# A graph layer on one Trainium2 core: the per-head square root moved from ScalarE to GpSimd

## The chip, the core and the metric

The kernel runs on one core of a Trainium2 chip. Five engines work side by side, each through its own queue of instructions, and wait for each other on semaphores: TensorE (PE, with its weight loads as PEld), VectorE (DVE), ScalarE (ACT), GpSimd (POOL) and SyncE (SP, which here only starts transfers). The metric is the device time of one execution in microseconds (us); lower is better. Before the change the median of 3 runs is 1806.3 us (1802.36 to 1808.8).

## The reference

6250 nodes with 256 features, 200000 edges from `src` to `dst`. Every row is normalised; then a gated graph aggregation and a linear attention with 8 heads of 32 features are added to it; then six experts with a choice of two per row follow. The change touches the normalisation inside the attention alone:

```python
def _ln(t, w, b, headc):                       # t: one head of the normalised row, headc = 32
    m = jnp.mean(t, axis=-1, keepdims=True)
    d = t - m
    std = jnp.sqrt(jnp.sum(d * d, axis=-1, keepdims=True) / (headc - 1))
    return w * (d / (std + EPS)) + b           # EPS = 1e-5
...
k = _ln(qkv, kln_weight, kln_bias, headc)
v = _ln(qkv, vln_weight, vln_bias, headc)
kv = jnp.einsum('bhnd,bhne->bhde', k, v) / N
out = jnp.einsum('bhnd,bhde->bhne', qkv, kv)
...
xn = _layernorm(x, axis=-1)
x = x + _L0_gnn_ref(xn, edge_index, ...) + _L0_mix_ref(xn[None], ...)[0]
x = x + _L0_ffn_ref(_layernorm(x, axis=-1)[None], ...)[0]
```

## The kernel before

The kernel has three stages. In the first, up to about 500 us of the span, VectorE sorts the 200000 edge keys by a bitonic network of 18 levels, and the other engines do the work on the node rows beside it. In the second the sorted edges are turned into one-hot matrices and multiplied with the rows, and in the third the experts run. The change lies in the first.

**The sort.** A level consists of passes, one for each bit of the distance; a pass is `exchange` once for each half of the keys, and each of its instructions is a minimum or a maximum of two 128x512 (or 128x320) pieces (L1673), or a `scalar_tensor_tensor` (L1681) in the pass in which signs turn. Distances of 128 and more are reached by turning the keys with TensorE: from level 8 on there are two turns in each level, one ahead of its first pass and one ahead of the pass of bit 6. A turn is a chain: VectorE ends a half, PE transposes it into the PSUM tensor `turned` (L1318), ACT copies the upper side out of it (L1075), and VectorE goes on, with its lower side read from PSUM.

**The front rounds.** 49 blocks of 128 rows are prepared in pairs: 24 rounds of two blocks and a last one of one block, `front_round(u)` on PE and on ACT, `spread(u)` on POOL. ACT normalises the rows (`norm`, L981), PE transposes them (L1241) and takes the head means out, once transposed (L1263) and once not (L1272, `ps_dev`). ACT squares the transposed form (L1000), PE sums the squares per head into `ps_var`, 128x16 (L1281). ACT copies `ps_dev` to `dev` (L1008, which waits for `zed_ready` of the round before), takes the square root of `ps_var` (L1010) and adds 1e-5 (L1012). POOL raises that to the power of -1 (L762, 128x16) and multiplies `dev` by it, head by head, into `zed` (L766, 128x512). At the end of the next round PE sums `zed` times itself (L1250, `sum_z(u - 1)`), which waits for `zed_ready` too. After the last round `finish_front` and a row of POOL instructions from L775 on make the gate and the matrix `kv`.

**What sets the order.** PE and ACT carry turns and rounds in one queue each, and the table says where the rounds stand: round 0 and then rounds 1 to 5 (`FRONT_FIRST`) stand ahead of the first turn of level 8; the pairs of rounds 6 and 7, 8 and 9, 14 and 15, 19 and 20 stand between two turns, as do 21 and 22, and all others stand alone between two turns (`FRONT_AT`, `FRONT_END`). So a turn can't start on PE, nor be copied on ACT, before the rounds ahead of it have been issued there. VectorE has no part in a round and meets it only in a turn; POOL has no part in the sort.

Of the kernel before, what the change touches and what calls it, by code (L numbers as in the profile page):

```python
# [15 lines left out]
ALU = mybir.AluOpType  # L16
ACT = mybir.ActivationFunctionType
# [12 lines left out]
HEADS = 8  # L30
# [208 lines left out]
def gps_layer(nc, a, out, y_table, kept_keys, mixed_rows, token_lists, first_shares):  # L239
    with ExitStack() as ctx:  # L240
# [81 lines left out]
        def early(n):  # L322
            at = used[0]
            used[0] += n
            assert used[0] <= SCRATCH
            return acc_mem[:, at:at + n]
# [25 lines left out]
        hid = early(2 * P)  # L352
        std, std_eps, over_std = (early(2 * HEADS) for _ in range(3))
        diag_sum = early(DIM).rearrange("p (h n) -> p h n", h=HALVES)
# [56 lines left out]
        def in_front(n):  # L411
            at = front_at[0]
            front_at[0] += n
            assert front_at[0] <= GROUP * ROW - P
            return gath_mem[:, at:at + n]
# [8 lines left out]
        minus_half = in_front(BLOCKS)  # L424
        minus_one, head_eps = (in_front(2 * HEADS) for _ in range(2))

# [19 lines left out]
        ps_var = bank(2)[:, 2 * P + BLOCKS:2 * P + BLOCKS + 2 * HEADS]  # L446
# [59 lines left out]
        S = {name: sem(name) for name in names}  # L506
# [10 lines left out]

        N_CONSTS = 21
        SPREAD_LINKS = 1
        N_SMALL = 8  # L520
# [160 lines left out]
        def _(pool):  # L681
# [16 lines left out]
            nc.gpsimd.memset(y_out[:, :, ROW:PART], 0.0).then_inc(S["consts"], 1)  # L698
            nc.gpsimd.memset(minus_one[:, :], -1.0).then_inc(S["consts"], 1)
            nc.gpsimd.memset(zed, 1.0).then_inc(S["consts"], 1)  # L700
            nc.gpsimd.memset(head_mean[:, :], 0.0).then_inc(S["pool_step"], 1)
# [42 lines left out]
            for part, (at, to) in enumerate(X_PARTS):  # L744
                variance, scale, shift = x_mean_var[:, at:to, 1], x_rstd[:, at:to], x_bias[:, at:to]
                links = n + 2 * part
# [7 lines left out]
            def spread(u, tiles, first):  # L754
                links = first + SPREAD_LINKS * u
                heads = tiles * HEADS
                halves = HALVES * tiles
                of, to = (v.rearrange("p k (h c) -> p k h c", c=HEAD_DIM)
                          for v in (dev[:, 0:tiles, :].rearrange("p s (h n) -> p (s h) n", n=P), zed[:, 0:halves, 0:P]))
                by = over_std[:, 0:heads].rearrange("p (k h) -> p k h", k=halves).unsqueeze(3).broadcast_to([P, halves, P // HEAD_DIM, HEAD_DIM])  # L760
                pool.wait_ge(S["var_ready"], 2 * u + 2)
                nc.gpsimd.tensor_tensor(over_std[:, 0:heads], std_eps[:, 0:heads], minus_one[:, 0:heads], ALU.pow).then_inc(S["pool_step"], 1)  # L762
                pool.wait_ge(S["pool_step"], links + 1)

                pool.wait_ge(S["z_summed"], u + 1)
                nc.gpsimd.tensor_tensor(to, of, by, ALU.mult).then_inc(S["zed_ready"], 1)  # L766
# [192 lines left out]
        def _(act):  # L959
# [36 lines left out]
            def front_round(u):  # L996
# [7 lines left out]
                if following:  # L1004
# [4 lines left out]
                act.wait_ge(S["var_ps"], u + 1)  # L1009
                nc.scalar.activation(std[:, 0:tiles * HEADS], ps_var[:, 0:tiles * HEADS], ACT.Sqrt).then_inc(S["var_ready"], 1)  # L1010
                act.wait_ge(S["var_ready"], 2 * u + 1)
                nc.scalar.activation(std_eps[:, 0:tiles * HEADS], std[:, 0:tiles * HEADS], ACT.Identity,  # L1012
                                     bias=head_eps[:, 0:1]).then_inc(S["var_ready"], 1)
                if not isinstance(u, int) or u + 2 <= PAIRS:
# [208 lines left out]
        def _(pe):  # L1223
# [31 lines left out]
            def front_round(u):  # L1255
# [8 lines left out]
                last.then_inc(S["devT_ps"], 1)  # L1264
                pe.wait_ge(S["var_ready"], 2 * u)
                for h in range(HALVES):
# [9 lines left out]
                heads = P // HEAD_DIM  # L1276
# [844 lines left out]
```

## Time and profile before

| | before |
|---|---|
| median of 3 runs | 1806.3 us |
| the profiled execution, its own time | 1806.3 us |
| its span in the trace | 1804.4 us |
| PE busy | 1466.0 us, 81% |
| DVE busy | 1341.6 us, 74% |
| ACT busy | 837.2 us, 46% |
| POOL busy | 665.6 us, 37% |

The profiled execution took 1.9 us more than its span, and its time is the median of the runs. Busy shares are means over three stages with different limits: in the first 40th slices of the span, which are the sort, DVE is at 8 or 9 tenths while PE is mostly at 4 to 7, and afterwards it is the other way round. The slices of the page:

```profile
PE   0357677745479999999999999999999659999996
DVE  8947999899957777777777777777777446676664
ACT  1235343335534555455555555545555225555553
POOL 1574445563411222222122222222222143337787
```

One digit stands for 45 us. The third slice, 90 to 135 us, is the one of the sort in which DVE stands at 4 tenths.

### The profile page before, as it was taken

How to read it: one execution, taken by the hardware profiler on the slowest of the kernel's cores; microseconds unless marked ns; L12 is line 12 of the kernel's file. 1: busy time of each engine (PE TensorE's matmuls, PEld its weight loads, DVE VectorE, ACT ScalarE, POOL GpSimd, SP SyncE). 2: the span in 40 equal slices, each digit the busy share in tenths (PEclk: the TensorE clock that was granted, in tenths of full speed). 3: DMA queues.
4: the chain of work that ended last, by engine and by line, in shares of the span. 5: the costliest groups of instructions: out<-in, count | busy, mean ns of one | idle time of the engine just before them, and what ended most of it. 6: DMA issues, size and time to landing. Idle time of an engine off the chain costs nothing.

```text
span 1804.4 us, 40257 instructions
## 1 busy us (share of the span) xinstructions
PE 1466.0 (81%) x12157; PEld 1358.3 (75%) x12157; DVE 1341.6 (74%) x3893; ACT 837.2 (46%) x2005; POOL 665.6 (37%) x672
## 2 busy tenths in 40 slices
PE   0357677745479999999999999999999659999996
PEld 0347566645468899988989899998999559998885
DVE  8947999899957777777777777777777446676664
ACT  1235343335534555455555555545555225555553
POOL 1574445563411222222122222222222143337787
PEclk9878787757789999999999999999999879999998
DMA  7000000003352101101010101101011054533442
GB/s 183 6 0 1 1 1 1 1 30 117 103 167 53 45 34 44 38 34 45 32 50 32 44 35 38 44 32 44 35 44 38 36 176 138 141 118 101 125 127 77
DMA packets 68021, 108.67 MB, mean 60 GB/s; under 512 B 14164, under 2 KB 47707, under 8 KB 67705
## 3 DMA queue, kind: packets, MB, share of 16 engines
q1 hardware_dynamic: 49720, 56.19, 11.3%
q0 software_dynamic: 18240, 51.74, 8.1%
q8 instruction: 29, 0.48, 0.1%
q14 instruction: 32, 0.26, 0.0%
HBM read 52.41 MB, written 57.47 MB: 61 GB/s over the span
## 4 chain that ended last, share of the span: by engine, by line
PE 49%; issue 19%; DVE 13%; POOL 8%; DMA 8%; ACT 1%; POOLq 1%; DVEq 0%; SPq 0%; ACTq 0%
PE turned L1379 15%; PE front L1379 12%; DVE sort_mem L1673 7%; PE turned L1361 7%; POOL acc_mem L762 5%; DMA token_lists<-feat_mem,list_at 5%; PE turned L1514 3%; PE front L1514 3%; PE front L1534 3%; DVE sort_mem L1781 1%; PE front L1408 1%; POOL base L937 1%; DMA base<-token_lists 1%; PE turned L1507 1%; POOL out_rows L930 1%
## 5 line engine op out<-in xcount | busy, mean ns | idle before, releaser
L1781 DVE TENSOR_TENSOR sort_mem<-lane_bf,sort_mem 128x512 bf16<-128x512 bf16 x1372 | 499.1, 407 | 178.8 <-PE turned L1361 163.4
L1119 ACT ACTIVATE a_ring<-turned 128x512 fp32r<-128x512 f32 (+2 forms) x686 | 371.0, 545 | 426.2 <-PE turned L1361 426.2
L1379 PE MATMUL turned<-y_all,a_ring 128*128 128x258 f32 x2450 | 388.8, 296 | 30.0 <-ACT a_ring L1119 30.0
L1379 PE MATMUL front<-y_all,a_ring 128*128 128x258 f32 x2352 | 378.5, 297 | 0.1
L1379 PEld LDWEIGHTS turned<-y_all,a_ring 128*128 128x128 f32 x2450 | 317.5, 190 | 35.7 <-ACT a_ring L1119 33.0
L1673 DVE TENSOR_TENSOR sort_mem<-sort_mem 128x320 f32<-128x320 f32 (+2 forms) x568 | 329.5, 643 | 3.0
L1379 PEld LDWEIGHTS front<-y_all,a_ring 128*128 128x128 f32 x2352 | 306.2, 190 | 5.5
L1361 PE MATMUL turned<-sort_mem 128*128 128x128 bf16 (+1 forms) x2695 | 258.9, 217 | 10.2 <-DVE sort_mem L1781 9.8
L1361 PEld LDWEIGHTS turned<-sort_mem 128*128 128x128 bf16 x2695 | 147.8, 98 | 49.7 <-DVE sort_mem L1781 16.2
L843 POOL COPY feat_mem<-node_id 128x1 int32 (+1 forms) x49 | 9.0, 183 | 429.8 <-DVE list_at L1890 429.8
L762 POOL TENSOR_TENSOR acc_mem<-acc_mem,gath_mem 128x16 f32<-128x16 f32 (+1 forms) x25 | 99.8, 3990 | 123.8 <-ACT acc_mem L1012 123.8
L2071 DVE COPY acc_mem<-feat_mem 128x1796 f32 x112 | 123.2, 1102 | 22.5 <-issue 22.5
L1318 PE MATMUL turned<-ident,sort_mem 128*128 128x128 f32 x286 | 61.5, 383 | 88.9 <-DVE sort_mem L1673 86.0
L847 POOL DMA_INDIRECT token_lists<-feat_mem,list_at x98 | 103.8, 1059 | 58.3 <-POOL feat_mem L843 41.5
L1318 PEld LDWEIGHTS turned<-ident,sort_mem 128*128 128x128 f32 x286 | 48.9, 199 | 98.0 <-DVE sort_mem L1673 94.9
L2079 DVE TENSOR_TENSOR base<-front,acc_mem 128x256 f32<-128x256 f32 x108 | 45.8, 424 | 102.0 <-PE front L1534 90.7
L1514 PE MATMUL turned<-sort_mem,acc_mem 128*128 128x128 f32 x864 | 116.0, 278 | 1.6 <-ACT sort_mem L1192 1.2
L1514 PE MATMUL front<-sort_mem,acc_mem 128*128 128x128 f32 x864 | 114.1, 275 | 0.0
L1534 PE MATMUL front<-acc_mem,sort_mem 128*128 128x256 f32 x432 | 111.2, 380 | 0.6 <-DVE base L2079 0.6
L1514 PEld LDWEIGHTS turned<-sort_mem,acc_mem 128*128 128x128 f32 x864 | 106.6, 194 | 2.4 <-ACT sort_mem L1192 1.7
L1514 PEld LDWEIGHTS front<-sort_mem,acc_mem 128*128 128x128 f32 x864 | 105.2, 192 | 0.1
L1198 ACT ACTIVATE sort_mem<-turned,acc_mem 128x128 f32<-128x128 f32 x216 | 67.5, 363 | 59.7 <-PE turned L1514 59.7
(254 smaller groups left out, 2182.7 us busy)
## 6 DMA issues: line engine op xcount, KB each, us to landing
base<-token_lists SPq DMA_DIRECT2D x54, 258.0 KB, 2.7
base<-token_lists SPq DMA_DIRECT2D x54, 130.0 KB, 2.1
gated_rows<-tab_mem SPq DMA_DIRECT2D x49, 128.5 KB, 3.1
late_mem<-mixed_rows SPq DMA_DIRECT2D x49, 128.0 KB, 2.0
mixed_rows<-base SPq DMA_DIRECT2D x12, 512.0 KB, 3.9
feat_mem<-in_L_ffn_expert_w SPq DMA_DIRECT2D x18, 256.0 KB, 5.4
base<-in_x SPq DMA_DIRECT2D x1, 3136.0 KB
base<-in_x SPq DMA_DIRECT2D x1, 2352.0 KB
```

Of the source, the lines that this page charges most:

```text
L762: nc.gpsimd.tensor_tensor(over_std[:, 0:heads], std_eps[:, 0:heads], minus_one[:, 0:heads], ALU.pow).then_inc(S["pool_step"], 1)
L847: nc.gpsimd.indirect_dma_start(out=token_lists, out_offset=bass.IndirectOffsetOnAxis(ap=list_at[slot][:, k:k + 1], axis=0), in_=token_row[ ...
L1119: nc.scalar.activation(a_ring[:, k % 2, :, :].rearrange("p s n -> p (s n)")[:, 0:width], ps_a[k % 2][:, 0:width], ACT.Copy).then_inc(S["a_ ...
L1198: nc.scalar.activation(to[:, s % 2, h * P:(h + 1) * P], ps[s % 2][:, h, :], ACT.Relu, bias=wts[:, s % PACK_SLOTS, bias_at + h:bias_at + h ...
L1318: last = nc.tensor.transpose(turned[:, at:at + P], held[:, at:at + P], ident[:, :])
L1361: last = nc.tensor.matmul(ps_a[k % 2][:, at:at + width], hot_dst[:, k % 2, n // 2, :, n % 2], hot_src[:, k % 2, n // 2, 0:width, n % 2], s ...
L1379: last = nc.tensor.matmul(ps_agg[odd], a_ring[:, k % 2, n, :], y_part(t, part), start=(t == 0 and part == 0), stop=(t == BLOCKS - 1 and pa ...
L1514: last = nc.tensor.matmul(ps[s % 2][:, o, :], wts[:, s % PACK_SLOTS, first:first + P], moving[:, s % 2, h * P:(h + 1) * P], start=(h == 0) ...
L1534: last = nc.tensor.matmul(ps_out[s % 2], hid_2[:, s % 2, h * P:(h + 1) * P], wts[:, s % PACK_SLOTS, at:at + DIM], start=(h == 0), stop=(h ...
L1673: nc.vector.tensor_tensor(outs[t], lower, upper, ops[t]).then_inc(sorted_half[half], 1)
L1781: nc.vector.tensor_tensor(hot[:, k % 2, 0:pairs, 0:lanes, :], lane_bf[:, 0:lanes, :].unsqueeze(1).broadcast_to([P, pairs, lanes, 2]), edge ...
L2071: nc.vector.tensor_copy(wts[:, s % PACK_SLOTS, :], flat_packs[:, bass.ds(at, PACK)]).then_inc(S["wts_ready"], 1)
```

## The change

ACT now only copies the variances out of PSUM (one `Copy` in place of `Sqrt` and `Identity` with a bias). POOL takes the root as a power of 0.5, adds 1e-5, and raises to -1 as before: three instructions ahead of its multiplication instead of one, each waiting for the one before. `var_ready` is raised once in a round instead of twice. There is a tile `var` and a constant `half_power`.

```diff
-        std, std_eps, over_std = (early(2 * HEADS) for _ in range(3))
+        var, std, std_eps, over_std = (early(2 * HEADS) for _ in range(4))
...
-        minus_one, head_eps = (in_front(2 * HEADS) for _ in range(2))
+        minus_one, half_power, head_eps = (in_front(2 * HEADS) for _ in range(3))
...
-        N_CONSTS = 21
-        SPREAD_LINKS = 1
+        N_CONSTS = 22
+        SPREAD_LINKS = 3
...
+            nc.gpsimd.memset(half_power[:, :], 0.5).then_inc(S["consts"], 1)
...
-                pool.wait_ge(S["var_ready"], 2 * u + 2)
+                pool.wait_ge(S["var_ready"], u + 1)
+                nc.gpsimd.tensor_tensor(std[:, 0:heads], var[:, 0:heads], half_power[:, 0:heads], ALU.pow).then_inc(S["pool_step"], 1)
+                pool.wait_ge(S["pool_step"], links + 1)
+                nc.gpsimd.tensor_tensor(std_eps[:, 0:heads], std[:, 0:heads], head_eps[:, 0:heads], ALU.add).then_inc(S["pool_step"], 1)
+                pool.wait_ge(S["pool_step"], links + 2)
                 nc.gpsimd.tensor_tensor(over_std[:, 0:heads], std_eps[:, 0:heads], minus_one[:, 0:heads], ALU.pow).then_inc(S["pool_step"], 1)
-                pool.wait_ge(S["pool_step"], links + 1)
+                pool.wait_ge(S["pool_step"], links + 3)
...
-                nc.scalar.activation(std[:, 0:tiles * HEADS], ps_var[:, 0:tiles * HEADS], ACT.Sqrt).then_inc(S["var_ready"], 1)
-                act.wait_ge(S["var_ready"], 2 * u + 1)
-                nc.scalar.activation(std_eps[:, 0:tiles * HEADS], std[:, 0:tiles * HEADS], ACT.Identity,
-                                     bias=head_eps[:, 0:1]).then_inc(S["var_ready"], 1)
+                nc.scalar.activation(var[:, 0:tiles * HEADS], ps_var[:, 0:tiles * HEADS], ACT.Copy).then_inc(S["var_ready"], 1)
...
-                pe.wait_ge(S["var_ready"], 2 * u)
+                pe.wait_ge(S["var_ready"], u)
```

On POOL, in the loop over the rounds, this stood in a row (here `acc_mem` holds the tiles of a round and `gath_mem` the constants):

```order
L762 TENSOR_TENSOR acc_mem<-acc_mem,gath_mem 128x16
L763 REGISTER_ALU
L765 REGISTER_ALU
L766 TENSOR_TENSOR acc_mem<-acc_mem 128x4x128
L768 REGISTER_ALU
L768 COMPARE_AND_BRANCH
```

and this stands there now:

```order
L763 TENSOR_TENSOR acc_mem<-acc_mem,gath_mem 128x16
L764 ISA
L765 TENSOR_TENSOR acc_mem<-acc_mem,gath_mem 128x16
L766 REGISTER_ALU
L767 TENSOR_TENSOR acc_mem<-acc_mem,gath_mem 128x16
L768 REGISTER_ALU
L771 TENSOR_TENSOR acc_mem<-acc_mem 128x4x128
L773 REGISTER_ALU
L773 COMPARE_AND_BRANCH
```

Two instructions of 128x16 are new ahead of the power of -1 (now L767) and of the multiplication (now L771). On ACT, in rounds 1 to 5, this stood from the square on (`front` is PSUM):

```order
L1000 ACTIVATE acc_mem<-front 128x512
L1002 ACTIVATE acc_mem<-front,gath_mem 128x256
L985 REGISTER_ALU
L988 ACTIVATE acc_mem<-front 128x512
L1008 ACTIVATE acc_mem<-front 128x512
L1010 ACTIVATE acc_mem<-front 128x16
L1011 ISA
L1012 ACTIVATE acc_mem<-acc_mem,gath_mem 128x16
```

and this stands there now:

```order
L1005 ACTIVATE acc_mem<-front 128x512
L1007 ACTIVATE acc_mem<-front,gath_mem 128x256
L990 REGISTER_ALU
L993 ACTIVATE acc_mem<-front 128x512
L1013 ACTIVATE acc_mem<-front 128x512
L1015 ACTIVATE acc_mem<-front 128x16
```

One activation of 128x16 is gone from each round, with the wait between the two. The table load that stood ahead of the first `Sqrt` is gone as well.

## Rows read from the trace of the kernel before

**Rows 1.** DVE's waits, 60 to 510 us: waiter, releaser, total, times, longest.
```profile
DVE sort_mem L1681 <- ACT sort_mem L1075: 39.9, 4, 28.2
DVE sort_mem L1673 <- ACT sort_mem L1075: 7.0, 4, 4.1
```

**Rows 2.** Timeline of rounds 3 to 4: start, us, engine, line, tiles, idle before.
```profile
123.14 0.59 ACT L1008 ACTIVATE acc_mem<-front 128x512 f32<-128x512 f32 x1
123.83 0.18 ACT L1010 ACTIVATE acc_mem<-front 128x16 f32<-128x16 f32 x1
124.05 0.31 ACT L1012 ACTIVATE acc_mem<-acc_mem,gath_mem 128x16 f32<-128x16 f32 x1
...
124.43 2.90 POOL L762 TENSOR_TENSOR acc_mem<-acc_mem,gath_mem 128x16 f32<-128x16 f32 x1 [2.20 <-ACT acc_mem L1012]
...
127.49 1.05 POOL L766 TENSOR_TENSOR acc_mem<-acc_mem 128x512 f32<-128x512 f32 x1 [0.16 <-POOL acc_mem L762]
...
129.43 0.59 ACT L1008 ACTIVATE acc_mem<-front 128x512 f32<-128x512 f32 x1
```

**Rows 3.** Timeline, ACT and DVE, from round 1 to the first turn.
```profile
109.69 0.60 ACT L1008 ACTIVATE acc_mem<-front 128x512 f32<-128x512 f32 x1 [32.21 <-POOL acc_mem L766]
...
139.45 1.12 DVE L1681 SCALAR_TENSOR_TENSOR sort_mem<-sort_mem,turned 128x256 f32<-128x256 f32 x2 [28.17 <-ACT sort_mem L1075]
```

**Rows 4.** Groups of POOL, 0 to 380 us: busy us, mean ns, idle before.
```profile
L750 POOL TENSOR_TENSOR tab_mem<-tab_mem,gath_mem 128x21 f32<-128x21 f32 (+1 forms) x2 | 9.0, 4512 | 0.2
L785 POOL TENSOR_TENSOR tab_mem<-tab_mem 128x2 f32<-128x2 f32 x1 | 0.2, 188 | 0.0
```

**Rows 5.** Groups of ACT, 0 to 380 us: the table load ahead of the root.
```profile
L1010 ACT ACT_TABLE_LOAD x1 | 1.3, 1283 | 0.0
```

**Rows 6.** Timeline of POOL, instructions beside DVE's passes; the last belongs to `finish_front`.
```profile
76.94 32.66 POOL L766 TENSOR_TENSOR acc_mem<-acc_mem 128x512 f32<-128x512 f32 x1 [0.16 <-POOL acc_mem L762]
...
153.25 4.84 POOL L766 TENSOR_TENSOR acc_mem<-acc_mem 128x512 f32<-128x512 f32 x1 [0.16 <-POOL acc_mem L762]
...
173.70 3.15 POOL L762 TENSOR_TENSOR acc_mem<-acc_mem,gath_mem 128x16 f32<-128x16 f32 x1 [9.97 <-ACT acc_mem L1012]
...
198.85 7.14 POOL L762 TENSOR_TENSOR acc_mem<-acc_mem,gath_mem 128x16 f32<-128x16 f32 x1 [14.27 <-ACT acc_mem L1012]
...
369.74 6.05 POOL L775 TENSOR_TENSOR tab_mem<-tab_mem 128x49 f32<-128x49 f32 x1 [3.46 <-ACT tab_mem L1035]
```

**Rows 7.** Timeline of rounds 19 and 20 and the turn behind them.
```profile
309.53 8.37 DVE L1673 TENSOR_TENSOR sort_mem<-sort_mem 128x320 f32<-128x320 f32 x17
...
311.24 7.55 POOL L762 TENSOR_TENSOR acc_mem<-acc_mem,gath_mem 128x16 f32<-128x16 f32 x1 [6.51 <-ACT acc_mem L1012]
...
320.09 0.60 ACT L1008 ACTIVATE acc_mem<-front 128x512 f32<-128x512 f32 x1 [3.74 <-POOL acc_mem L766]
...
324.61 0.75 DVE L1681 SCALAR_TENSOR_TENSOR sort_mem<-sort_mem,turned 128x256 f32<-128x256 f32 x2 [6.72 <-ACT sort_mem L1075]
```

**Rows 8.** Timeline, ACT of rounds 7 to 9 and 15, DVE behind their turns.
```profile
158.18 0.60 ACT L1008 ACTIVATE acc_mem<-front 128x512 f32<-128x512 f32 x1 [3.28 <-POOL acc_mem L766]
...
162.53 0.83 DVE L1681 SCALAR_TENSOR_TENSOR sort_mem<-sort_mem,turned 128x256 f32<-128x256 f32 x2 [2.77 <-ACT sort_mem L1075]
...
172.40 0.59 ACT L1008 ACTIVATE acc_mem<-front 128x512 f32<-128x512 f32 x1
...
178.70 0.59 ACT L1008 ACTIVATE acc_mem<-front 128x512 f32<-128x512 f32 x1
...
183.59 0.75 DVE L1681 SCALAR_TENSOR_TENSOR sort_mem<-sort_mem,turned 128x256 f32<-128x256 f32 x2
...
246.69 0.59 ACT L1008 ACTIVATE acc_mem<-front 128x512 f32<-128x512 f32 x1
...
259.06 0.74 DVE L1681 SCALAR_TENSOR_TENSOR sort_mem<-sort_mem,turned 128x256 f32<-128x256 f32 x2
```

**Rows 9.** Timeline, ACT, round 11, which waits for round 10 of POOL.
```profile
211.70 0.59 ACT L1008 ACTIVATE acc_mem<-front 128x512 f32<-128x512 f32 x1
```

## The prediction

> **What bounds the kernel now.** I read the page's slices first: the sort keeps DVE at 8 or 9 tenths for the first 500 us, so what the change costs or saves is what it does to DVE's waits there. Then DVE's waits [rows 1]: nearly all are for ACT's copy out of a turn, 39.9 us in 4 waits and 7.0 us in 4, and one of them alone is 28.2 us. A turn stands in the queues of PE and ACT behind the front rounds, so the next view is the timeline of a round where DVE is idle [rows 2]. From one L1008 to the next it is 129.43 - 123.14 = 6.29 us. POOL is in that loop with slack: its power starts 1.29 us after L1008, takes 2.90, then 0.16 idle and 1.05 for the multiplication, which ends at 128.54; the next L1008 waits for it and starts at 129.43, 0.89 us later. ACT and PE, handing the pair to and fro, set the 6.29.
>
> The last view is POOL's own timeline beside DVE's passes [rows 6]. The same two instructions there often take far longer: the multiplication of round 0 took 32.66 us and held ACT for 32.21 us [rows 3], and a power took 7.14 where 2.90 is its time. Seven of POOL's instructions in this stage are stretched by over 3 us in this way (at 76.94, 153.25, 198.85, 280.93, 295.03, 311.24 and 350.21; the first three stand in rows 6, 311.24 in rows 7), and in each case DVE was issuing minima and maxima back to back. The power at 311.24 ended at 318.79, 0.9 us after DVE's run of 17 ended at 317.90 [rows 7]. Others in the same kind of run passed with little delay, as the power at 173.70 with 3.15 us [rows 6]. I call the first sort held. Which one is held can't be read ahead; about one in three that start in such a run were.
>
> The Trainium skill (SBUF — State Buffer, Who interferes with whom) says that a VectorE instruction with two SBUF inputs contends with a GpSimd instruction that reads SBUF, and that the one issued first blocks the other for its whole length. The trace agrees on who contends. By the rule read for single instructions a hold would be one DVE instruction of about 0.5 us, and three more POOL instructions a round would cost at most that each; the 32.66 us and 7.14 us of rows 6 show holds over whole runs, so the measurement decides and the sum below uses the runs. By the rule alone the terms (b), (c), (f) and (g) below would go, and some 14 us would be left of it.
>
> **The change, part by part.** *ACT.* Each round loses L1012 and the wait ahead of it: POOL started 0.60 us after L1010 did (123.83 to 124.43) [rows 2], and now starts 0.18 us and about 0.07 for the semaphore after it, so 0.94 us after L1008. The table load of 1.28 us ahead of the first root goes too [rows 5]; it stood in round 0, ahead of ACT's wait of 32.21 us, and POOL was then busy until 73.5 with the row roots, so I count it as nothing. *POOL.* A power costs by its columns: 49 columns in two instructions took 9.02 us [rows 4], 0.184 each, and 16 took 2.90 [rows 2], 0.181 each; the exponent was -0.5 in the first and -1 in the second, so I take 2.90 for 0.5 as well. Its bounds are 0.2 us (as a plain operation, if 0.5 has a short way) and 3.15 (a power beside DVE that was not held [rows 6]). The added sum of 16 columns is near the 0.19 us of a multiplication with 2 columns [rows 4]; I take 0.20, between 0.19 and the 1.05 of one with 512. Each link waits 0.16 us as L766 does. The chain is then 2.90 + 0.16 + 0.20 + 0.16 + 2.90 + 0.16 + 1.05 = 7.53 us, where it was 4.11.
>
> *The loop.* L1008 waits for the product of the round before. Start of L1008, plus 0.94, plus 7.53, plus 0.08 to wake ACT, is 8.55 us: POOL now sets the pace, and a round costs 2.26 us more wherever it follows another without room.
>
> *Where there is no room.* (a) Rounds 1 to 5 stand ahead of the first turn with DVE idle. The first L1008 was at 109.69, and DVE went on at 139.45 [rows 3]. Now the fifth is 4 x 8.55 = 34.2 later, at 143.89, and PE's L1250, released by POOL in the same moment, stands ahead of the turn as it did in round 7, where DVE went on 4.35 us after L1008 (158.18 to 162.53) [rows 8]. That is 148.2, a loss of 8.8 us. (b) Round 0: the sum now starts where the held multiplication started, at 76.94. If the sum is held in its place it ends near 108.7 and the rest, 2.90 + 1.05 and links, ends at 113: a loss of 3.3; if the second power is held, 1.1; if the product again, 0. I take 1. (c) Round 6, whose product was held to 158.09 [rows 6]: again 0 to 3.4 by which link is held, I take 1.2. (d) Rounds 8 and 9: L1008 of 9 moves from 178.70 to 172.40 + 8.55 = 180.95 or, with 0.9 us of small delays beside DVE, to 181.8; plus 4.35 DVE goes on at 185.3 to 186.2 instead of 183.59 [rows 8]: 1.7 to 2.6, I take 2. (e) Rounds 14 and 15: 246.69 + 8.55 + 4.35 = 259.6 to 260.5 against 259.06 [rows 8], and round 14 itself comes a little late: 0.5 to 2.5, I take 1.5. (f) Rounds 19 and 20: the first power, held to 318.79, is followed by 0.16 + 0.20 + 0.16 + 2.90 + 0.16 + 1.05 = 4.63 instead of 1.21, so L1008 of round 20, at 320.09, and DVE behind it, which waited 6.72 us already, come 3.4 us later [rows 7]; less 0.1 for the shorter ACT: 3.3. If it isn't held, 0. (g) After the held powers of rounds 10, 17 and 18 (the first ends at 205.99 [rows 6]) the chain now ends 4.6 us later, 210.6, just ahead of the L1008 that waits for it at 211.70 [rows 9]. A second hold in the chain makes it some 3 us late. Three such places at about one third each: 0 to 9, I take 3. (h) Rounds 23, 24 and the end: two chains in a row without room, one of them held, and L775 behind them, itself held for 6.05 us [rows 6] so that part of the delay vanishes in it: 0 to 5, I take 2.
>
> The pairs 21 and 22, and the single rounds not named, have more room behind them than 2.3 us or more than 8.55 us between their L1008, and that hides them; without that cover each would cost 2.3 us. DVE itself is slowed little: I find about 0.9 us where a 512-column product passes through a run, nothing for a power. What comes after the sort starts later by what the sort loses, with no wait of DVE behind it that could take it up, as the waits of rows 1 end with the sort.
>
> The sum is 8.8 + 1 + 1.2 + 2 + 1.5 + 3.3 + 3 + 2 = 22.8 us. The profiled execution took 1806.3 us, 1.9 more than its span, and is the median of the runs, so nothing is to be shifted: 1829 us. With all low ends it is 8.8 + 1.7 + 0.5 = 11, so 1817; with all high ends 8.8 + 3.3 + 3.4 + 2.6 + 2.5 + 3.3 + 9 + 5 = 37.9, so 1844.
>
> **The rivals.** *Room everywhere.* A root on POOL costs nothing if its power of 0.5 is a plain operation, the low bound. The chain is then 4.83 us, 0.94 + 4.83 + 0.08 = 5.85 is below ACT's loop of 6.29 - 0.22 = 6.07, and 5 rounds win 0.2 each: 1805. Against it stands that a power of -0.5 costs as much per column as one of -1.
>
> *Round 0 gets through (faster).* ACT was held 32.21 us by one instruction. If sum, second power and product of round 0 pass between DVE's instructions, L1008 of round 1 starts near 82 instead of 109.69, and rounds 1 to 5 run beside the sort: 82.3 + 4 x 9.5 (8.55 and the small delays) + 4.35 = 124.6 instead of 139.45, a gain of 14.8. With the low ends of (c) to (h), 2.2, that is 1806.3 - 12.6 = 1794. It decides only if nearly all of some 16 POOL instructions between 77 and 120 us escape; one in three didn't, so few of its five rounds would be won. If only round 0 escapes, one round of 8.55 is won and the sum is near 1820, which lies in the range.
>
> *Holds multiply.* Twice as many instructions read SBUF beside DVE's runs. If most chains are held twice, each of some 10 places loses a further 2 to 3 us: 1850. For it speaks that a hold ends when DVE runs dry, so a chain of four can be held again by the next run; against it, that late rounds leave DVE idle, which frees POOL.
>
> By the Trainium skill (ScalarE: Activation LUTs, Table sets: the hidden batching unit) the root is in a set of its own, and the load that goes would be worth about 2.7 us, an estimate from that page. Here the load is 1.28 us and stands ahead of a wait of 32.21, and the page's price would not change it.
>
> **How the numbers follow.** The forecast with its low and high ends 0.80; holds multiply 0.08; room everywhere 0.05; round 0 gets through, all or nearly all, 0.07. About 0.3%, 5.4 us, is what a measurement of this kernel can tell from no change. The range from 1811 to 1846 leaves out the two rivals at or below 1806, the greater part of the one at 1850, and a little at the low end, together under 2 in 10. Faster 0.06, same 0.07, slower 0.87.
>
> **What would show it.** In the trace after: two POOL groups of 128x16 of at least 2.9 us each and one near 0.2; L1008 (now L1013) of rounds 1 to 5 at 8.5 us apart, with ACT and PE waiting for the product (L771) in each; DVE's longest wait near 37 us instead of 28.2; DVE's waits 15 to 25 us longer in all, with new ones of 1 to 4 us at the turns behind rounds 9, 15 and 20; nothing changed after the sort but its start. It is wrong if the power of 0.5 is short, if the long wait of ACT for round 0's product ends far ahead of 109 us, or if the time is lost after 500 us.

## The result, and the profile after

The changed kernel took 1832.5 us, median of 4 runs (1824.58 to 1840.27), against 1806.3 us before (1802.36 to 1808.8): ratio 1.0156, 95% interval 1.0124 to 1.019. In a second set of runs, on another occasion, it was 1827.3 us against 1810.7 us: ratio 1.0093, 1.0061 to 1.0125. The intervals hardly touch, and the runs of one kernel spread by 6 to 21 us: the 21 recorded executions of the changed kernel ahead of that second set lie between 1824.58 and 1845.41 us, with a median of 1834.0. The estimates of the loss are 17 to 28 us, its sign is without doubt. The forecast was 1829 us.

| | before | after |
|---|---|---|
| the profiled execution, its own time | 1806.3 us | 1826.6 us |
| span | 1804.4 us | 1824.9 us |
| sort ends (keys stored from) | 495.70 us | 517.64 us |
| from there to the end | 1308.7 us | 1307.3 us |
| POOL busy | 665.6 us | 729.7 us |
| ACT busy | 837.2 us | 827.0 us |

The sort ends 21.9 us later and nothing is lost behind it. DVE's waits for ACT's copies, 60 to 530 us of the kernel after, in the columns of [rows 1]:

```profile
DVE sort_mem L1683 <- ACT sort_mem L1077: 59.9, 6, 39.9
DVE sort_mem L1675 <- ACT sort_mem L1077: 7.8, 4, 4.1
```

L1683 and L1675 are L1681 and L1673 of before. The waits for ACT's copy out of a turn have grown from 46.9 to 67.7 us, by 20.8, and the longest from 28.2 to 39.9. POOL in rounds 0 to 2 of the kernel after (L763 power of 0.5, L765 sum, L767 power of -1, L771 product):

```profile
73.59 3.26 POOL L763 TENSOR_TENSOR acc_mem<-acc_mem,gath_mem 128x16 f32<-128x16 f32 x1
76.93 31.91 POOL L765 TENSOR_TENSOR acc_mem<-acc_mem,gath_mem 128x16 f32<-128x16 f32 x1
108.92 3.14 POOL L767 TENSOR_TENSOR acc_mem<-acc_mem,gath_mem 128x16 f32<-128x16 f32 x1
112.14 1.05 POOL L771 TENSOR_TENSOR acc_mem<-acc_mem 128x512 f32<-128x512 f32 x1
114.03 2.90 POOL L763 TENSOR_TENSOR acc_mem<-acc_mem,gath_mem 128x16 f32<-128x16 f32 x1 [0.84 <-ACT acc_mem L1015]
117.01 0.22 POOL L765 TENSOR_TENSOR acc_mem<-acc_mem,gath_mem 128x16 f32<-128x16 f32 x1
117.30 2.91 POOL L767 TENSOR_TENSOR acc_mem<-acc_mem,gath_mem 128x16 f32<-128x16 f32 x1
120.29 1.05 POOL L771 TENSOR_TENSOR acc_mem<-acc_mem 128x512 f32<-128x512 f32 x1
122.18 2.90 POOL L763 TENSOR_TENSOR acc_mem<-acc_mem,gath_mem 128x16 f32<-128x16 f32 x1 [0.84 <-ACT acc_mem L1015]
```

In rounds 1 and 2 the chain is what was forecast: 2.90, 0.22, 2.91, 1.05. POOL now idles only 0.84 us in a round, where it was 2.20 [rows 2]: it sets the pace, 122.18 - 114.03 = 8.15 us. In round 0 it was the sum of 16 columns, 0.22 us of work, that was held, for 31.91 us, from the very place where the product was held before [rows 6]. ACT's L1013 (before: L1008) of rounds 1, 2 and 5:

```profile
113.28 0.60 ACT L1013 ACTIVATE acc_mem<-front 128x512 f32<-128x512 f32 x1 [38.21 <-POOL acc_mem L771]
121.43 0.60 ACT L1013 ACTIVATE acc_mem<-front 128x512 f32<-128x512 f32 x1 [1.01 <-POOL acc_mem L771]
...
145.88 0.60 ACT L1013 ACTIVATE acc_mem<-front 128x512 f32<-128x512 f32 x1 [2.40 <-POOL acc_mem L771]
```

The first comes 3.59 us later than before [rows 3], the next four are 8.15 apart, and each waits for POOL. Where the 21.9 us went is read from DVE's instruction behind a turn, after and before. After:

```profile
150.52 1.13 DVE L1683 SCALAR_TENSOR_TENSOR sort_mem<-sort_mem,turned 128x256 f32<-128x256 f32 x2 [39.87 <-ACT sort_mem L1077]
174.40 0.84 DVE L1683 SCALAR_TENSOR_TENSOR sort_mem<-sort_mem,turned 128x256 f32<-128x256 f32 x2 [3.38 <-ACT sort_mem L1077]
198.94 0.75 DVE L1683 SCALAR_TENSOR_TENSOR sort_mem<-sort_mem,turned 128x256 f32<-128x256 f32 x2 [3.34 <-ACT sort_mem L1077]
231.83 1.29 DVE L1675 TENSOR_TENSOR sort_mem<-turned,sort_mem 128x512 f32<-128x512 f32 x2 [1.37 <-ACT sort_mem L1077]
275.96 0.75 DVE L1683 SCALAR_TENSOR_TENSOR sort_mem<-sort_mem,turned 128x256 f32<-128x256 f32 x2 [1.18 <-ACT sort_mem L1077]
344.99 0.75 DVE L1683 SCALAR_TENSOR_TENSOR sort_mem<-sort_mem,turned 128x256 f32<-128x256 f32 x2 [9.92 <-ACT sort_mem L1077]
403.67 1.29 DVE L1675 TENSOR_TENSOR sort_mem<-turned,sort_mem 128x512 f32<-128x512 f32 x2 [4.13 <-ACT sort_mem L1077]
```

The same places before are 139.45, 162.53, 183.59, 259.06 and 324.61 [rows 3, 7, 8], and these two:

```profile
215.04 1.29 DVE L1673 TENSOR_TENSOR sort_mem<-turned,sort_mem 128x512 f32<-128x512 f32 x2 [0.54 <-ACT sort_mem L1075]
381.80 1.29 DVE L1673 TENSOR_TENSOR sort_mem<-turned,sort_mem 128x512 f32<-128x512 f32 x2 [4.13 <-ACT sort_mem L1075]
```

The delay grows to 11.07, 11.87, 15.35, 16.79, 16.90, 20.38 and 21.87 us. These are the places behind rounds 5, 7, 9, 11, 15, 20 and 24. The prediction's terms (a) and (b) end at the first of them, (c) at the second, (d) at the third, (g) for round 10 at the fourth, (e) at the fifth, the rest of (g) and (f) at the sixth, (h) at the seventh.

### The profile page after: what moved, and what is told of

The parts are those of the page before. It is cut to its first block, busy times and chain, and to the rows that moved or that the text cites. A ratio compares the mean times of both kernels' runs of the same rounds, so it can differ in the third digit from the quotient of the medians.

```text
span 1824.9 us, 40304 instructions
## 1 busy us (share of the span) xinstructions
PE 1475.7 (81%) x12157; PEld 1366.7 (75%) x12157; DVE 1342.9 (74%) x3893; ACT 827.0 (45%) x1979; POOL 729.7 (40%) x723
## 4 chain that ended last, share of the span: by engine, by line
PE 52%; issue 16%; DVE 13%; POOL 9%; DMA 7%; ACT 1%; DVEq 1%; POOLq 1%; SPq 0%; ACTq 0%
PE turned L1381 15%; PE front L1381 13%; PE turned L1363 7%; DVE sort_mem L1675 7%; POOL acc_mem L763 4%; DMA token_lists<-feat_mem,list_at 4%; PE turned L1516 4%; PE front L1516 4%; PE front L1536 3%; POOL acc_mem L765 2%; DVE sort_mem L1783 1%; PE front L1410 1%; PE turned L1509 1%; DVE sort_mem L1683 1%; DMA gath_mem<-in_dst 1%
## 5 line engine op out<-in xcount | busy, mean ns | idle before, releaser
L1675 DVE TENSOR_TENSOR sort_mem<-sort_mem 128x320 f32<-128x320 f32 (+2 forms) x568 | 329.6, 642 | 3.0
L763 POOL TENSOR_TENSOR acc_mem<-acc_mem,gath_mem 128x16 f32<-128x16 f32 (+1 forms) x25 | 90.3, 3612 | 79.5 <-ACT acc_mem L1015 79.5
L935 POOL DMA_INDIRECT first_shares<-base x54 | 54.3, 1005 | 106.9 <-DVE base L2085 106.9
```

The source lines that it names most:

```text
L763: nc.gpsimd.tensor_tensor(std[:, 0:heads], var[:, 0:heads], half_power[:, 0:heads], ALU.pow).then_inc(S["pool_step"], 1)
L935: nc.gpsimd.indirect_dma_start(out=to, out_offset=id_of(s), in_=tok[:, s, X2_AT:X2_AT + DIM], in_offset=None, bounds_check=last_row, oob_i ...
L1675: nc.vector.tensor_tensor(outs[t], lower, upper, ops[t]).then_inc(sorted_half[half], 1)
```

## The experiments

The headings give the number of timed executions. The theory had two parts. *Pace:* a POOL chain of over some 5 us sets the pace of rounds that follow each other. *Holds:* a POOL instruction that reads SBUF may be kept out for as long as VectorE's instructions stand back to back, and what was held in round 0 costs 32 us whichever instruction it is. The rivals were that the loss is in the root's move itself (ScalarE's side, other waits) and that the place in time or the kind of instruction makes a hold. A ratio is always to the kernel before as it ran on the same occasion.

**The changed kernel again, 6 executions.** No edit.

> The changed kernel once more, to narrow its ratio and to get a second trace of it. My theory (POOL's chain of 7.3 us sets the pace of rounds that follow each other, and the rest hangs on which POOL instruction is held by VectorE's runs): L1013 of rounds 1 to 5 is 8.15 us apart again to 0.1, and the sum of round 0 is held again near 32 us, since nothing ahead of it varies; the holds of later rounds may sit elsewhere, and the median is 1829 to 1836 with a spread of over 10 us. The rival, that the loss is a fixed one and the spread of the first four runs was chance: all runs within 4 us.

Measured: 1827.3 us (1818.76 to 1831.33), a spread of 12.6 us, so the rival of a fixed loss falls, and the median lies a little under my 1829 to 1836. L1013 is 8.15 us apart again, and the sum of round 0 was held again for 31.91 us. The second trace repeats the first to within 1 us up to 345 us; then one more sum was held, in round 21, and VectorE waited once more, behind round 22:

```profile
353.14 7.35 POOL L765 TENSOR_TENSOR acc_mem<-acc_mem,gath_mem 128x16 f32<-128x16 f32 x1
```

```profile
369.45 1.29 DVE L1675 TENSOR_TENSOR sort_mem<-turned,sort_mem 128x512 f32<-128x512 f32 x2 [7.15 <-ACT sort_mem L1077]
```

That execution's span is 4.5 us longer than the first's. So one kernel's executions can differ by which instructions are held.

**A longer chain on the kernel before, 4 executions.** Root and epsilon stay on ScalarE.

```diff
+                nc.gpsimd.tensor_tensor(spare[:, 0:heads], std_eps[:, 0:heads], minus_one[:, 0:heads], ALU.pow)...
+                pool.wait_ge(S["pool_step"], links + 1)
+                nc.gpsimd.tensor_tensor(spare_2[:, 0:heads], spare[:, 0:heads], head_eps[:, 0:heads], ALU.add)...
+                pool.wait_ge(S["pool_step"], links + 2)
                 nc.gpsimd.tensor_tensor(over_std[:, 0:heads], std_eps[:, 0:heads], minus_one[:, 0:heads], ALU.pow)...
```

> The kernel before, root and epsilon still on ScalarE, but POOL carries one more power and one more sum of 128x16 into spare tiles ahead of its own. My theory: the loss comes from the length of POOL's chain alone; a round in a row now costs 0.37 more than after the change since L1012 is still there, 8.5 us, and the kernel takes 1828 to 1842. The rival, that the root itself, the ScalarE side or the changed waits cost the time: within 4 us of 1806.

Measured: 1834.8 us against 1810.7, ratio 1.0137 (1.0102 to 1.0173). ACT's copy of rounds 1 and 2, whose line is L1012 here, in this kernel's timeline:

```profile
112.98 0.60 ACT L1012 ACTIVATE acc_mem<-front 128x512 f32<-128x512 f32 x1 [36.28 <-POOL acc_mem L770]
121.55 0.60 ACT L1012 ACTIVATE acc_mem<-front 128x512 f32<-128x512 f32 x1 [1.73 <-POOL acc_mem L770]
```

8.57 us apart, where 8.5 was expected. So POOL's longer chain is enough for the loss, with the root still on ScalarE. It lost 24 us where the change lost 17 on the same occasion; in its trace the first powers of rounds 6 and 8 were held as well (8.62 and 8.47 us), and VectorE waited 9.84 and 10.01 us behind rounds 7 and 9, where it waited 3.38 and 3.34 in the changed kernel.

**The change without the power of 0.5, 10 executions.** The root is left out: 1 / (var + 1e-5).

```diff
-                nc.gpsimd.tensor_tensor(std[:, 0:heads], var[:, 0:heads], half_power[:, 0:heads], ALU.pow)...
-                pool.wait_ge(S["pool_step"], links + 1)
-                nc.gpsimd.tensor_tensor(std_eps[:, 0:heads], std[:, 0:heads], head_eps[:, 0:heads], ALU.add)...
+                nc.gpsimd.tensor_tensor(std_eps[:, 0:heads], var[:, 0:heads], head_eps[:, 0:heads], ALU.add)...
```

> The changed kernel without the power of 0.5 (that part of the computation is left out): a sum and a power of -1 ahead of the product, ScalarE with one Copy. My theory: the chain is 0.22 + 0.08 + 2.90 + 0.08 + 1.05 = 4.33 us, below what ScalarE and TensorE need for a round, 6.07, so rounds 1 to 5 are 6.1 us apart and the kernel takes 1800 to 1809, with all the loss gone. The rival, that additional links and their chances of being held cost most of it whatever their length: the sum alone leaves a third or more of the loss, 1814 or more.

Measured: 1805.6 us against 1810.7, ratio 0.9972 (0.9945 to 0.9999). Rounds 3 and 4 of ACT, 6.08 us apart (6.07 expected), with no wait for POOL:

```profile
124.81 0.59 ACT L1011 ACTIVATE acc_mem<-front 128x512 f32<-128x512 f32 x1
130.89 0.59 ACT L1011 ACTIVATE acc_mem<-front 128x512 f32<-128x512 f32 x1
```

One instruction of 2.9 us a round accounts for the loss: with it gone the added sum costs nothing that can be told from the noise, and the rival of links and their holds falls. Round 0 was not freed here either. The hold fell on the power of -1, which began just behind the start of a run of VectorE (six instructions from 73.88 us on):

```profile
73.99 37.29 POOL L765 TENSOR_TENSOR acc_mem<-acc_mem,gath_mem 128x16 f32<-128x16 f32 x1
```

**A probe in round 0, one execution.** Behind the first power of round 0 stand two more instructions into spare tiles.

```diff
+                if probe:
+                    nc.gpsimd.memset(spare[:, :], 0.0)
+                    nc.gpsimd.tensor_scalar(spare_2[:, :], var[:, :], 2.0, None, ALU.mult)
```

> The changed kernel with two more POOL instructions in round 0 alone, at the place where the sum of 128x16 was held for 31.91 us: a memset of 128x32 into a spare tile (it reads nothing), and behind it a tensor_scalar of 128x32 (one SBUF input). If a hold is VectorE keeping GpSimd from reading SBUF, the memset takes under 0.3 us and the tensor_scalar is held to near 109 us. If only instructions with two SBUF inputs are held, the tensor_scalar passes and the sum behind it is held. If the place in time decides and not the instruction, the memset itself is held for some 30 us.

Measured: 1827.0 us. Both probes were of 16 columns, not the 32 that I wrote. POOL's timeline in round 0:

```profile
77.31 0.11 POOL L766 MEMSET acc_mem<- 128x16 f32 x1
77.39 31.90 POOL L767 TENSOR_SCALAR acc_mem<-acc_mem 128x16 f32<-128x16 f32 x1
109.25 0.51 POOL L768 TENSOR_TENSOR acc_mem<-acc_mem,gath_mem 128x16 f32<-128x16 f32 x1
```

The memset, which reads nothing, passed in 0.11 us; the tensor_scalar behind it, with one SBUF input, was held for 31.90. So the place in time alone doesn't hold, and neither two inputs nor the power are needed for it; what sets the memset apart is that it reads nothing. This is one memset in one execution, and some readers pass a run too [rows 6], so it is an indication and no proof. What speaks for it is that in every trace without gaps in which POOL has round 0, the first reader behind round 0's first POOL instruction was held: the product before, the sum after, the power without the root, the tensor_scalar here. The Trainium skill (SBUF — State Buffer, Who interferes with whom) also puts it on reading: a VectorE instruction with two SBUF inputs contends with a GpSimd instruction that reads SBUF, not with one that only writes it. This trace agrees, 0.11 against 31.90 us.

**One power of -0.5, 13 executions.** The epsilon goes inside the root, by ScalarE, and POOL's chain has the length of before.

```diff
-                nc.scalar.activation(var[:, 0:tiles * HEADS], ps_var[:, 0:tiles * HEADS], ACT.Copy)...
+                nc.scalar.activation(var[:, 0:tiles * HEADS], ps_var[:, 0:tiles * HEADS], ACT.Identity, bias=head_eps[:, 0:1])...
...
+            nc.gpsimd.memset(half_power[:, :], -0.5)...
...
+                nc.gpsimd.tensor_tensor(over_std[:, 0:heads], var[:, 0:heads], half_power[:, 0:heads], ALU.pow)...
```

> The changed kernel with one power on POOL: ScalarE copies the variance with 1e-5 added (Identity with a bias), POOL raises it to -0.5 and multiplies; the epsilon stands inside the root instead of behind it. The chain is as long as before the change, 4.1 us, and ScalarE has lost L1012. My theory: rounds 1 to 5 are 6.1 us apart, a gain of 0.2 each, everything else as before: 1800 to 1810, ratio 0.996 to 1.001. The rival, that moving the root off ScalarE costs by itself (the place where POOL reads var, the waits): 1820 or more.

Measured: 1808.0 us against 1812.8, ratio 0.9968 (0.9954 to 0.9982): a root off ScalarE costs nothing when POOL's chain doesn't grow, and seems to gain about 0.3%. The kernel before was slower on this occasion than on the first (1812.8 against 1806.3), which is why only the ratio is compared. The profiled execution was the slowest of its 13, 1818.1 us, and its trace says why: rounds 1 to 5 won a little, with a first wait of 27.28 us instead of 28.17, but VectorE then waited 6.41 and 6.64 us behind rounds 7 and 9, after powers held for over 8.8 us:

```profile
163.62 0.84 DVE L1679 SCALAR_TENSOR_TENSOR sort_mem<-sort_mem,turned 128x256 f32<-128x256 f32 x2 [6.41 <-ACT sort_mem L1073]
...
190.51 0.75 DVE L1679 SCALAR_TENSOR_TENSOR sort_mem<-sort_mem,turned 128x256 f32<-128x256 f32 x2 [6.64 <-ACT sort_mem L1073]
```

**Rounds 0 to 5 on VectorE, 4 executions.** On the kernel before: VectorE does reciprocal and product of six rounds between its passes.

```diff
+            n -= SPREAD_LINKS * 6
+            with nc.gpsimd.Fori(6, PAIRS) as u:
...
+EARLY_AFTER = ((4, 1), (5, 4), (5, 1), (6, 3), (6, 0), (7, 4))
...
+            def early_spread(u):
...
+                dve.wait_ge(S["var_ready"], 2 * u + 2)
+                nc.vector.reciprocal(over_std[:, :], std_eps[:, :])...
+                dve.wait_ge(S["key_step"], 16 + 1 * u + 1)
+                dve.wait_ge(S["z_summed"], u + 1)
+                nc.vector.tensor_tensor(to, of, by, ALU.mult).then_inc(S["zed_ready"], 1)
```

> The kernel before, with reciprocal and product of rounds 0 to 5 on VectorE, between its passes of levels 4 to 7, and POOL from round 6 on. My theory: ScalarE's wait of 32 us in round 0 is a hold of POOL; without it the five rounds run beside the sort, VectorE's wait of 28.2 us at the first turn falls to 3 to 6 us, six times about 0.8 us are added to VectorE, net 17 to 22 us, so 1785 to 1792. The rival, that something else keeps rounds 1 to 5 from running beside levels 5 to 7 (TensorE's clock, ScalarE, row loads): VectorE's first wait stays over 15 us.

Measured: 1790.4 us against 1812.8, ratio 0.987 (0.9843 to 0.9897), 22 us off; VectorE's wait at the first turn, 28.17 us before [rows 3], is now 0.58, in front of the first of these rows of VectorE; the second is its product of round 0:

```profile
116.29 1.13 DVE L1694 SCALAR_TENSOR_TENSOR sort_mem<-sort_mem,turned 128x256 f32<-128x256 f32 x2 [0.58 <-ACT sort_mem L1077]
```

```profile
74.15 0.69 DVE L1663 TENSOR_TENSOR acc_mem<-acc_mem 128x512 f32<-128x512 f32 x1
```

With POOL out of rounds 0 to 5, ScalarE's wait of 32 us is gone, and TensorE, ScalarE and the row loads let these rounds run beside the sort. So the wait was POOL's held product.

**Gaps on the kernel before, 6 executions.** VectorE waits for its own result once in each pass of levels 5 to 7.

```diff
                     if n < end:
                         exchange(*passes[n], 0)
+                        if passes[n][0] in (5, 6, 7):
+                            dve.wait_ge(sorted_half[0], instructions_before(*passes[n], 0) + instructions(*passes[n], 0))
```

> The kernel before, with one wait added on VectorE in each of the 18 passes of levels 5 to 7: after the lower half of a pass it waits for that half's result. My theory: a hold lasts as long as VectorE's instructions overlap, and ends where VectorE waits for its own result; with such a gap in each pass, every 2 us, no POOL instruction between 77 and 109 us takes over 4 us, rounds 1 to 5 run beside the sort, and VectorE's wait of 28.2 us falls to under 8. The gaps cost 0.1 to 0.2 us each, 2 to 4 us, and the products 0.9 each: 1783 to 1795. The rival, that the hold ends by the kind of instruction or the half that is sorted at 109 us and not by a gap: the product of round 0 takes over 30 us as before and the kernel 1808 to 1814.

Measured: 1793.8 us against 1812.8, ratio 0.9904 (0.9882 to 0.9925). POOL's product of round 0, the power and product of round 1 and the power of round 2:

```profile
76.61 1.24 POOL L766 TENSOR_TENSOR acc_mem<-acc_mem 128x512 f32<-128x512 f32 x1 [0.16 <-POOL acc_mem L762]
79.03 2.96 POOL L762 TENSOR_TENSOR acc_mem<-acc_mem,gath_mem 128x16 f32<-128x16 f32 x1 [1.18 <-ACT acc_mem L1012]
82.14 1.58 POOL L766 TENSOR_TENSOR acc_mem<-acc_mem 128x512 f32<-128x512 f32 x1 [0.16 <-POOL acc_mem L762]
86.96 3.15 POOL L762 TENSOR_TENSOR acc_mem<-acc_mem,gath_mem 128x16 f32<-128x16 f32 x1 [3.23 <-ACT acc_mem L1012]
```

What took 32.66 us takes 1.24, and none of POOL's instructions up to 112 us takes over 3.3 but the row roots. The hold of the kernel before ended at 109.6 us, and the groups of VectorE tell what changed there. Before, in 77 to 109 us, and then in 109.5 to 111.5 us (busy us, mean ns, idle before):

```profile
L1673 DVE TENSOR_TENSOR sort_mem<-sort_mem 128x512 f32<-128x512 f32 x27 | 17.4, 681 | 0.0
L1673 DVE TENSOR_TENSOR sort_mem<-sort_mem 128x320 f32<-128x320 f32 x27 | 12.7, 508 | 0.0
...
L1673 DVE TENSOR_TENSOR sort_mem<-sort_mem 128x320 f32<-128x320 f32 x4 | 2.5, 670 | 0.1
```

For 32 us no idle time is to be seen, and neighbouring instructions overlap. These eight of the kernel before took 4.09 us together, though four of 512 columns last 0.68 us each and four of 320 columns 0.48, which is 4.65 (a merged row names only its first shape):

```profile
78.22 4.09 DVE L1673 TENSOR_TENSOR sort_mem<-sort_mem 128x512 f32<-128x512 f32 x8
```

In the last four instructions, 109.5 to 111.5 us, only the upper half is left to sort, each pass must wait for the one before, and there is 0.1 us of idle time. With the gaps the window of 77 to 109 us has 0.3:

```profile
L1673 DVE TENSOR_TENSOR sort_mem<-sort_mem 128x320 f32<-128x320 f32 x20 | 10.5, 569 | 0.3
```

The first turn's wait is under 0.5 us. The price can be read behind the second turn of level 8. VectorE there with the gaps, and before:

```profile
123.20 1.29 DVE L1673 TENSOR_TENSOR sort_mem<-turned,sort_mem 128x512 f32<-128x512 f32 x2 [1.38 <-ACT sort_mem L1075]
```

```profile
144.38 1.29 DVE L1673 TENSOR_TENSOR sort_mem<-turned,sort_mem 128x512 f32<-128x512 f32 x2 [1.40 <-ACT sort_mem L1075]
```

144.38 less the 28.17 us of idling is 116.21. So 7.0 us were added, 0.44 of them the wait that is left at the first turn. Eight instructions with POOL's power and product of round 1 beside them took 5.07 us; the same eight before, in the row above, took 4.09:

```profile
79.41 5.07 DVE L1673 TENSOR_TENSOR sort_mem<-sort_mem 128x512 f32<-128x512 f32 x8
```

I estimate the rest as 0.9 to 1 us for each product that now passes beside the sort, five more than before, and some 2 for 18 gaps.

**The same gaps on the changed kernel, 10 executions.**

> The changed kernel with the same 18 waits on VectorE. My theory: four POOL instructions a round now each find a gap, so a round takes 9 to 11 us beside the sort and three of the five rounds fit before 111 us; VectorE's first wait falls from 39.9 us to 8 to 20, and the kernel takes 1798 to 1815. It stays behind the kernel before with the same gaps by 8 to 25 us, since the longer chain is still there. If the gaps don't end holds: 1830 to 1838.

Measured: 1804.5 us against 1812.8, ratio 0.9967 (0.9944 to 0.9989), and the longest waits of VectorE behind a turn are these three:

```profile
121.03 1.12 DVE L1683 SCALAR_TENSOR_TENSOR sort_mem<-sort_mem,turned 128x256 f32<-128x256 f32 x2 [5.00 <-ACT sort_mem L1077]
172.71 0.75 DVE L1683 SCALAR_TENSOR_TENSOR sort_mem<-sort_mem,turned 128x256 f32<-128x256 f32 x2 [9.52 <-ACT sort_mem L1077]
316.61 0.75 DVE L1683 SCALAR_TENSOR_TENSOR sort_mem<-sort_mem,turned 128x256 f32<-128x256 f32 x2 [9.92 <-ACT sort_mem L1077]
```

The first wait fell from 39.87 to 5.00, further than the 8 to 20 that I gave: four rounds of 9.0 to 9.3 us fit beside the sort, not three. It stays 10.7 us behind the kernel before with the same gaps: that is what the longer chain costs once the big wait is gone, with the holds that still fall on it behind level 7.

**Gaps and one power together, 6 executions.**

> Both edits that helped: one power of -0.5 on POOL with 1e-5 added inside the root by ScalarE, and VectorE's 18 waits in levels 5 to 7. My theory: with the long wait gone, the shorter ScalarE part of a round stands beside VectorE's work and brings nothing more, so it is as fast as the kernel before with the gaps alone, ratio 0.987 to 0.992, 1785 to 1796, and VectorE waits under 1 us at the first turn. The rival, that the two gains add: 0.985 or less.

Measured: 1784.0 us against 1811.4, ratio 0.985 (0.9822 to 0.9879), the fastest version of the study. My expectation of 0.987 to 0.992 missed and the rival's 0.985 was met: the gains add, though the upper end of the interval reaches into my range. The sort ends at 471.73 us, with the gaps alone at 476.81. VectorE's waits for ACT in this kernel:

```profile
DVE sort_mem L1679 <- ACT sort_mem L1073: 8.9, 2, 6.6
DVE sort_mem L1671 <- ACT sort_mem L1073: 6.5, 3, 4.1
```

Together 15.4 us, against 21.5 with the gaps alone: a wait of 1.67 us behind rounds 6 and 7 and one of 2.77 behind round 22 are among those that aren't there. That these would vanish I had not seen; whether by the shorter ScalarE part or because holds fell elsewhere, one trace of each can't tell.

**Gaps in levels 5 to 15 of the changed kernel, 10 executions.** The same edit with `range(5, 16)`.

> The changed kernel with such a wait in each pass of levels 5 to 15 (110 of them). It parts the two causes left after level 7: pace and holds. My theory: no power is held for over 4 us any more, so VectorE's wait behind rounds 19 and 20, 9.9 us, falls under 4, and the one behind rounds 10 and 11, 9.5 us with the gaps of levels 5 to 7 alone, under 3; the waits behind the pairs 6 and 7, 8 and 9 stay at 2 to 4, being pace. The gaps cost 0.14 us each, some 13 us more than those of levels 5 to 7 alone, against some 14 us of waits won: 1798 to 1810, the same within noise as with the gaps of levels 5 to 7. If late holds don't end at gaps: 1815 or more, with the waits of 9 us still there.

Measured: 1802.6 us against 1811.4, ratio 0.9958 (0.9935 to 0.9981). No POOL instruction of a round is over 4 us any more, and the waits of 9.52 and 9.92 us are

```profile
168.68 0.75 DVE L1683 SCALAR_TENSOR_TENSOR sort_mem<-sort_mem,turned 128x256 f32<-128x256 f32 x2 [4.14 <-ACT sort_mem L1077]
317.23 0.75 DVE L1683 SCALAR_TENSOR_TENSOR sort_mem<-sort_mem,turned 128x256 f32<-128x256 f32 x2 [3.34 <-ACT sort_mem L1077]
```

So late holds end at gaps as well, and cost about 5.4 and 6.6 us at these two places; what is left I read as pace. The first of them stands behind rounds 8 and 9, not 10 and 11 as I had written. As expected the gaps took about as much as they gave: VectorE's waits for ACT fell from 35.0 to 24.2 us in all, while the sort ended at 491.21 us against 489.17. So 92 more gaps cost some 12.8 us, 0.14 each.

## Why the prediction was right, point by point

The sign, the mechanism and the size came out: 22.8 us forecast, 20.5 in the profiled span, 26 between the first medians and 17 between the second. Its terms were less good than their sum, several errors cancelled, and that the forecast hit the profiled execution within 3 us is in part luck.

- **The chain.** A power of 0.5 takes 2.90, as one of -1 does, so the low bound (a plain operation) is out. The sum took 0.22, forecast 0.20. The links took 0.08, not the 0.16 taken from L766 [rows 2], so the chain is 7.31 us and not 7.53; and POOL starts 0.75 us after L1013, not 0.94, since L1015 follows L1013 after 0.49 us where L1010 followed L1008 after 0.69. The period is 8.15 us instead of 8.55.
- **(a) and (b)**, 8.8 + 1 forecast, 11.07 measured. (a) alone was 7.5, forecast too high by 1.3, mainly since the period was shorter; (b) was 3.6, forecast too low by 2.6: the sum was held in its place, which the text gave as 3.3 and weighed down to 1. The change of the first L1008, 109.69 to 113.28, is that term. It was held so in all three traces with this chain and no gaps (the changed kernel twice and the longer chain), so here the average over cases was the wrong thing to take: in these, up to 77 us the executions differ by under 0.5 us in time and not in order. That the two errors partly cancel is luck.
- **(c)** 1.2 forecast, 0.8 measured. **(d)** 2 forecast, 3.5 measured, a term sized too small: L1013 of round 8 stood at 185.36, 5.34 us behind VectorE's step behind the turn ahead of it, where it was 4.25 before, and that of round 9 at 194.42: a period of 9.06, above the 8.55 but within the 0.9 us of small delays that the working allowed. **(e)** 1.5 forecast, 0.1 measured, too large.
- **(f) and (g)**, 3.3 + 3 forecast, 1.44 + 3.48 = 4.9 measured. The first power of round 19 was held again (7.33 us) and the next L1013 came behind the longer rest of the chain, as worked out: of the 3.48 us, 3.2 are the growth of the wait behind round 20, from 6.72 to 9.92, so of (g) little but round 10 is left.
- **(h)** 2 forecast, 1.5 measured.
- **The signs.** VectorE's longest wait was 39.9 us, near 37 forecast; the waits behind rounds 9, 15 and 20 grew by 3.3, 1.2 and 3.2 us, forecast 1 to 4.
- **Nothing behind the sort** holds: 1308.7 and 1307.3 us.
- **The rivals.** Room everywhere falls by the power's 2.90. Round 0 did not get through, but the mechanism of that rival is real and the largest thing in this kernel: freeing round 0 and the rounds behind it gave 19 us with gaps and 22 us with the six rounds on VectorE. Holds multiply is seen in small: one more hold in the second trace, 4.5 us of span.
- **The single-instruction rule** that the prediction set aside: the trace stays with the measurement, 31.90 us for one small instruction. The gaps suggest what joins the two: VectorE's instructions overlap (eight of them, 4.65 us long in sum, in 4.09 us), so in such a run there may be no end of one at which GpSimd gets in, and a wait of VectorE for its own result makes one. That a gap ends a hold is shown; that the overlap is the reason is argued.

What stays open is the start of a hold: why a power begun inside such a run at 173.70 passes in 3.15 us and another at 198.85 does not [rows 6]. Near 73.5 us the power of 0.5, begun ahead of the run of six, passed in 3.26 us, and in the version without the root the power of -1, begun 0.11 us behind the start of the same run, was held for 37.29. No run here goes further.

## What to carry to other kernels

Before a small operation goes to an engine with idle time, add up that engine's own chain in a round and compare it with the length of the round: the 2.9 us moved to POOL, 5 rounds in a row with VectorE idle behind them, cost more than a share of 37% busy suggests, while the root as one power of -0.5, with the epsilon inside it, cost nothing. And when GpSimd must read SBUF beside a long run of two-input VectorE instructions, give the run a gap every few instructions (here a wait for its own last result, 0.1 to 0.14 us each): a hold of 32 us went, and the kernel became 1% faster, with the single power 1.5%.

## What the runs showed of the hardware

- GpSimd's power costs by columns, not by exponent: 2.90 us for 128x16 with 0.5, -0.5 and -1. A sum of that size is 0.22 us.
- A GpSimd instruction that reads SBUF took 31.9 to 37.3 us beside VectorE's run of minima and maxima, whether it was a sum, a product, a power or a tensor_scalar with one input; the one memset at the same place took 0.11 us.
- A wait of VectorE on its own result, 0.1 to 0.14 us by estimate, ends a hold: with 18 and with 110 such waits none of the rounds' instructions was held in the stretch that they covered.
- In the other direction VectorE paid about 1 us, by estimate, for a 128x512 product of GpSimd in its run (5.07 against 4.09 us for the same eight instructions, with a power, the product and a gap beside them), more than the 0.69 us that its own product of that size took in the version with rounds 0 to 5 on VectorE.
